# Which engine copies transposed tiles out of PSUM in an attention and FFN kernel

## What was changed

All copies of transposed blocks from PSUM to SBUF go to VectorE, in stage A (into `xfg`) and in stage B (into `ptb`). Before, batches alternated between VectorE and ScalarE. Banks, waits, sizes and the order of emission stay as they are.

```diff
@@ emit_transp_group
-                if b == 0:
-                    ev = read_bank("vector", [bank],
-                                   lambda e, d=dst, s=srcb: e.tensor_copy(d, s),
-                                   inc="vS")
-                else:
-                    ev = read_bank("scalar", [bank],
-                                   lambda e, d=dst, s=srcb: e.copy(d, s),
-                                   inc="sS")
+                ev = read_bank("vector", [bank],
+                               lambda e, d=dst, s=srcb: e.tensor_copy(d, s),
+                               inc="vS")
                 ev_evacT[(i, b)] = ev
@@ emit_tail_transp
-            if b % 2 == 0:
-                ev = read_bank("vector", [bank],
-                               lambda e, d=dst, s=bank.ap: e.tensor_copy(d, s),
-                               waits=fence_pt, inc="vS")
-            else:
-                ev = read_bank("scalar", [bank],
-                               lambda e, d=dst, s=bank.ap: e.copy(d, s),
-                               waits=fence_pt, inc="sS")
+            ev = read_bank("vector", [bank],
+                           lambda e, d=dst, s=bank.ap: e.tensor_copy(d, s),
+                           waits=fence_pt, inc="vS")
```

## The computation

```python
x = x + _layernorm(_L0_attn_ref(_layernorm(x, axis=-1), L0_attn_W_qkv, L0_attn_W_out), axis=-1)
x = x + _layernorm(_L0_ffn_ref(_layernorm(x, axis=-1), L0_ffn_router_w, L0_ffn_w1, L0_ffn_b1, L0_ffn_w2, L0_ffn_b2), axis=-1)
...
y = jnp.einsum('bsh,oh->bso', x, W_qkv).reshape(*x.shape, 3)
q, k, v = (y[..., 0], y[..., 1], y[..., 2])
scores = jnp.einsum('bqh,bkh->bqk', q, k) * scale
attn = jax.nn.softmax(scores, axis=-1)
ctx = jnp.einsum('bqk,bkh->bqh', attn, v)
out = jnp.einsum('bsh,oh->bso', ctx, W_out)
```

## Where the time went without the edit

| | |
|---|---|
| time, median of 2 (range) | 1816.32 us (1815.37 to 1817.27) |
| the profiled execution's own time | 1810.76 us |
| its span, slowest core (of 1800.7 to 1809.2) | 1809.2 us |
| TensorE matmul (PE) busy | 1427.2 us, 79% |
| VectorE (DVE) busy | 409.5 us, 23% |
| ScalarE (ACT) busy | 684.0 us, 38% |
| chain that ended last | PE 70%, issue 8%, ACT 8%, DVE 7%, DMA 5% |

### Its profile

How to read it: one execution, slowest core, us unless ns; L and a number is a source line. 1 busy time by engine, 2 the same in 40 slices (tenths; PEclk the granted TensorE clock), 3 DMA queues, 4 the chain that set the end, 5 groups by cost and what they waited for, 6 DMA issues and landing times.

```text
span 1809.2 us, 19478 instructions; the slowest of 8 cores (1800.7 to 1809.2 us)
## 1 busy us (share of the span) xinstructions
PE 1427.2 (79%) x6816; PEld 649.5 (36%) x6816; DVE 409.5 (23%) x910; ACT 684.0 (38%) x1389; POOL 170.8 (9%) x149
## 2 busy tenths in 40 slices
PE   0588988778787777888877777863898798898896
PEld 0233343333343333333333333321343343343342
DVE  0133232222322222222222222222201201201100
ACT  0642334441333333333333333334354354354334
POOL 1000000000000000000000000112013013013003
PEclk9999998999898888888888888886899999899898
DMA  9311121100401000110111000868803002002002
GB/s 145 60 35 41 47 47 24 24 0 1 88 7 29 27 14 19 30 30 30 30 30 30 30 30 30 115 118 153 127 24 82 12 23 80 15 4 90 1 1 82
DMA packets 51617, 81.55 MB, mean 45 GB/s; under 512 B 19648, under 2 KB 27840, under 8 KB 51520
## 3 DMA queue, kind: packets, MB, share of 16 engines
q0 software_dynamic: 27280, 50.35, 16.1%
q1 hardware_dynamic: 24240, 29.94, 5.3%
HBM read 97.08 MB, written 20.97 MB: 65 GB/s over the span
## 4 chain that ended last, share of the span: by engine, by line
PE 70%; issue 8%; ACT 8%; DVE 7%; DMA 5%; POOL 1%; DVEq 0%; ACTq 0%; POOLq 0%; SPq 0%
PE pAll L185 35%; PE pAll L160 31%; PE pAll L216 2%; DMA xgb<-xo 2%; DMA qs<-qstage 2%; ACT ptb L785 1%; DVE m L707 1%; DVE vt L517 1%; ACT sqa L387 1%; DVE xfg L455 1%; DVE ptb L781 1%; DVE qstage L487 1%; DMA x2lt<-x2s 1%; PE pAll L1097 1%; POOL eot L1233 1%
## 5 line engine op out<-in xcount | busy, mean ns | idle before, releaser
L160 PE MATMUL pAll<-kf,qtile 128*128 128x512 bf16 x1024 | 252.5, 407 | 8.5 <-ACT diagb L760 4.5
L160 PE MATMUL pAll<-x2f,w1b 128*128 128x512 bf16 x1024 | 238.1, 397 | 22.5 <-ACT h1g L1198 18.3
L185 PE MATMUL pAll<-vt,ptb 128*128 128x512 bf16 x1024 | 225.7, 381 | 0.8 <-ACT ptb L785 0.8
L185 PE MATMUL pAll<-w2b,h1g 128*128 128x512 bf16 x1024 | 221.7, 379 | 4.1 <-ACT h1g L1198 4.1
L707 DVE TENSOR_REDUCE m<-pAll 128x1 f32<-128x512 f32 x128 | 88.5, 692 | 333.5 <-PE pAll L160 331.7
L160 PEld LDWEIGHTS pAll<-x2f,w1b 128*128 128x128 bf16 x1024 | 103.0, 101 | 155.3 <-issue 46.1
L160 PEld LDWEIGHTS pAll<-kf,qtile 128*128 128x128 bf16 x1024 | 106.1, 104 | 144.2 <-issue 41.1
L216 PE MATMUL pAll<-diagb,pbuf 128*128 128x128 bf16 x512 | 58.9, 267 | 112.1 <-ACT ptb L785 72.5
L185 PEld LDWEIGHTS pAll<-w2b,h1g 128*128 128x128 bf16 x1024 | 99.9, 98 | 125.9 <-issue 6.0
L185 PEld LDWEIGHTS pAll<-vt,ptb 128*128 128x128 bf16 x1024 | 100.7, 98 | 123.1 <-issue 3.9
L718 ACT ACTIVATE pbuf<-pAll,nb 128x512 bf16<-128x512 f32 x128 | 87.4, 683 | 145.4 <-DVE nb L712 145.4
(11 more groups left out here) (113 smaller groups left out, 1185.9 us busy)
## 6 DMA issues: line engine op xcount, KB each, us to landing
xrt<-xo POOLq DMA_DIRECT2D x16, 512.0 KB, 6.0
x2s<-x2t SPq DMA_DIRECT2D x16, 512.0 KB, 3.2
w1b<-w POOLq DMA_DIRECT2D x8, 1024.0 KB, 32.7
w2b<-w POOLq DMA_DIRECT2D x4, 2048.0 KB, 43.6
x2rt<-x2s SPq DMA_DIRECT2D x16, 512.0 KB, 4.8
y<-yt SPq DMA_DIRECT2D x16, 512.0 KB, 3.5
xgb<-xo POOLq DMA_DIRECT2D x16, 256.0 KB, 5.3
qs<-qstage POOLq DMA_DIRECT2D x16, 256.0 KB, 2.6
```

The source lines that it names most:

```text
L160: return e.matmul(o(), l(), r(), start=st, stop=sp)
L185: return e.matmul(o(), l(), r(), start=st, stop=sp)
```

## Expected

TensorE was taken to set the pace in the attention stage, idling at probability transposes behind ScalarE's queued copies. 60 - 6 - 3 = 51 us, taken as 54 with the clock, gave 1762 us, between 1747 and 1780.

## On the chip

New time over old: 0.9682, so faster.

The kernel after takes 1756.13 us (median of 12 runs) against 1813.2 us for the kernel before (10 runs): ratio 0.9682, 95% interval 0.9661 to 0.9703, so 3.2% faster. The prediction was 1762 us, between 1747 and 1780. In some executions the chip grants some cores a lower clock whatever the kernel, and in the first four experiments nearly all were of this kind, so those are read by stage, on the cores named there.

What follows compares the result with a forecast made beforehand.

Steps and rivals of the forecast that it cites:

- a wait that vanishes: Stage B, probability transposes: ScalarE's copies no longer queue behind the layer-norm chain; 4.32 us in 14 iterations, about 60 us less.
- slower serial copies: Stage B: VectorE does eight copies in a row; 0.4 us more for each of 16 tiles, 6 us in all.
- 3 us more in stage A: Projection stage, transposes: one engine alone starts each of eight groups some 0.4 us later, 3 us in all.
- 3 us less for the clock: TensorE's granted clock should be low for a shorter time, so a little more comes back: 54 us taken instead of 51.
- The rival: All 24 transpose rounds: serial VectorE copies stretch them, the stall moves behind its queue; about 1815 us; within 2%: chance 0.05.

Runs made afterwards that it cites:

- the first four experiments: Against the kernel before: only stage B's copies moved, 1818.0 us; only stage A's, 1839.66; only the chain after the copies, 1832.55; only statistics after sixth k copy, 1886.77.

## Review

### Why the prediction was right

The forecast was 1762 us, built as 60 us less for a wait that vanishes, 6 us more for slower serial copies, 3 us more in stage A and 3 us less for the clock: 54 us less in all. The kernel went from 1813.2 to 1756.13 us, ratio 0.9682 (0.9661 to 0.9703).

**The main cause: ScalarE's copies of the transposed probabilities stood in its queue behind the layer-norm chain of an older tile, and TensorE waited for them.** Stage B, where this wait stood, gave 46.6 of the 57.9 us by which the slowest core's span shrank. In a tile before the change VectorE copied batch 0 at 907.40 us, ScalarE batch 1 only at 912.20, behind the chain; the next scores started 8.70 us after the first copy, afterwards 4.65 us. Moving the ScalarE chain behind the copies, with every copy on its old engine, gave 1732.5 us, ratio 0.9533 (0.9494 to 0.9572); in its steady tiles the scores restarted 4.21 us sooner, and the other 2.6 us of the 6.81 us that such a tile gained were clock. If VectorE had merely been the better copier, that kernel would have stayed where it was. Doing both, the copies of the probabilities on VectorE and the chain behind them, gave stage B 656.4 to 661.9 us, no better than the change alone (653.3 to 660.6 us): both take away the same wait.

**Serial copies (6 us): the right sign, too dear.** I had 4.32 us saved and 0.4 us given back by each tile up to the restart of the scores, 3.92 us net; the traces show 8.70 - 4.65 = 4.05 us. Counted from the first transposes of a tile, the scores restart after 10.96 us before the change, 6.75 us with only the chain moved and 6.92 us with the change, so the free queue is worth 4.21 us and the serial copies cost 0.17 us a tile. The copies on VectorE ran back to back, four in 2.60 us. The Trainium skill, "VectorE: DVE Perf Modes", section on the TRN2 errata, has a table from which such a copy from PSUM, with no speed-up by a perf mode, comes to 120 + 512 cycles at 0.96 GHz on VectorE, 658 ns, and 172 + 512 at 1.2 GHz on ScalarE, 570 ns, both estimates. The traces have 692 and 586 ns, so its order of the two holds and both run a little above it.

**The clock: the sign was wrong.** I expected a little back because the low clock should last a shorter time. It did last shorter, at 0.50 from 908.7 to 919.0 us before and from 877.5 to 884.3 us afterwards. Yet the 16 score matmuls behind the transposes went from 5.06 to 5.70 us, and the score matmuls together from 252.5 to 262.5 us. That is the 0.65 us between 4.05 and the 3.40 us that a tile really gained, 9 us over 14 tiles. What counts is how much dense work lies in the low stretch: the scores had 2.9 us of it before (916.1 to 919.0) and 4.2 us afterwards (880.1 to 884.3), and 1.3 us more at half the rate cost half of that, 0.65 us. Before, much of the low stretch had lain over idle time, where it cost nothing:

```profile
909.00:916.00 7.00, 2.43 (x20) 1.78 (x21) 1.55 (x3) 4.37 (x10) 2.88 (x2) 0.50 0.02 9
916.00:919.00 3.00, 3.00 (x10) 1.16 (x9) 0.24 (x1) 0.59 (x1) 0.02 (x1) 0.50 0.83 220
919.00:935.00 16.00, 16.00 (x75) 7.24 (x74) 1.69 (x4) 1.56 (x4) 0.00 (x0) 1.00 0.12 38
```

These are windows of the kernel before (engines' busy times, then the granted clock). The same of the kernel after, from the end of the transposes:

```profile
877.00:880.00 3.00, 2.28 (x20) 1.42 (x19) 2.53 (x5) 2.42 (x7) 0.00 (x0) 0.58 0.00 0
880.00:884.30 4.30, 4.30 (x13) 1.56 (x12) 1.58 (x3) 0.31 (x1) 2.90 (x2) 0.50 0.14 45
884.30:899.00 14.70, 14.70 (x70) 6.66 (x68) 1.20 (x4) 1.56 (x4) 0.00 (x0) 1.00 0.26 77
```

The Trainium skill, "TensorE: Matmul & The Clock Gate", Part 1, lists two states of the gate, 1.2 GHz when the array has been idle and 2.4 GHz when it has been busy. The stretches at 0.50 and 1.00 agree; ahead of the low stretch of the kernel after, TensorE was not wholly idle but busy for 1.34 of the 4.10 us from 873.2 to 877.3.

**Stage A: "3 us more" was half of the account.** The slower rounds are there: from the first transposes to the first projection the seven later groups take 44.0 us together where they took 39.7, and the first group 6.8 instead of 8.7, so 2.4 us more in all. But ScalarE, rid of its copies, began the next group's statistics 4.4 us sooner (284.39 against 288.77 us), and VectorE's k copies, queued behind a wait for them, no longer came too late: three stalls of TensorE, 2.17 + 4.79 + 3.42 = 10.4 us, vanished. The k matmuls were also busy for 3.5 us less, 120.7 against 124.2 us. Stage A went from 489.4 to 479.3 us. With stage A's copies moved alone it took 472.7 to 477.6 us on all cores; with the copies left alternating and VectorE's statistics emitted after the sixth k copy it took 476.7 to 480.7 us on cores 4 to 7, the stalls gone as well. I had looked only at the transposes themselves and not at what stands behind the copies in ScalarE's queue.

The forecast thus landed 6 us from the result partly by luck, because errors cancelled: stage A gave 10.1 us where 3 us of loss stood in the sum, and stage B gave 46.6 us where 60 - 6 + 3 = 57 us stood, clock included. Of the 6 us, 3 are the start: I counted from 1816.32 us, the median of two runs, and ten gave 1813.2 us.

**The rival** had the copies on VectorE take 0.9 us a batch and the stall move behind its queue, for 1815 us. A copy took 0.65 us in a run of four and the rounds 0.76 us a batch, and VectorE's queue held nothing longer there than a row sum of 1.21 us ahead of the first copy, as it did before.

What stays open is which of two levels a tile's clock settles at. With alternating copies and the chain behind them, tiles with the same instructions and the same waits had a pitch (from one tile's first transposes to the next's) of 44.27 or 40.96 us on one core, all of the 3.31 us being matmuls at 1.2 instead of 2.4 GHz. Its eight cores reached the short pitch at different tiles, two at tile 2 and all by tile 7, and kept it. With the copies of the probabilities all on VectorE, with the chain moved or not, tiles 3 to 13 had a pitch of 44.19 to 44.62 us on all eight cores; three cores had one short tile before that (tile 2, 41.30 to 41.34 us) and fell back. With the chain behind the copies in both, the engine of the copies is the only difference between the kernels, so it decides which level is kept. Whether it does so by the pace of the copies or by where the gaps fall was not settled.

### What to carry to other kernels

When TensorE waits for a copy, look at what stands ahead of the copy in its engine's queue before judging the copy: here the faster engine for it (586 against 692 ns) was the worse choice, because a 5 us chain stood in front. Moving the work or moving the obstacle takes the same wait away, and the second can be worth more (0.9533 against 0.9682 here). Follow the queue behind the removed work too: what now starts earlier may release another engine elsewhere, as it did the k copies in stage A.

### What was not expected of the hardware

TensorE's granted clock made one and the same tile cost 44.27 or 40.96 us, with every wait alike to 0.01 us. Sixteen 512-column matmuls took 3.61 us at the full clock and 5.30 us when the clock fell to half 1.1 us after they began (granted 1.00 and, on average over the stretch, 0.66). The pitches of three kernels, 47.77 us before, 44.37 us after and 40.96 us with only the chain moved, lie 3.40 and 3.41 us apart, though the restart of the scores moved by 4.04 us in the first step (10.96 to 6.92 us after the first transposes) and by only 0.17 us in the second (6.92 to 6.75 us). An edit that shortens a gap can so gain less, or much more, than the gap.
